# Block-diagonal attention products as 64-token blocks on two row groups, with quarters done in pairs

**Profiler page.** How to read it: one execution, slowest core, us unless ns; L and a number is a source line. 1 busy time by engine, 2 the same in 40 slices (tenths; PEclk the granted TensorE clock), 3 DMA queues, 4 the chain that set the end, 5 groups by cost and what they waited for, 6 DMA issues and landing times. The chain is left out here.

```text
span 836.7 us, 16471 instructions
## 1 busy us (share of the span) xinstructions
PE 783.0 (94%) x5261; PEld 699.5 (84%) x5261; DVE 605.3 (72%) x1563; ACT 581.4 (69%) x1080; POOL 298.3 (36%) x335
## 2 busy tenths in 40 slices
PE   8697899999999999999999999999999999999765
PEld 6487798988989898898989898898889889897655
DVE  4776769687776869687676968777685978767371
ACT  3745768686876869686776868687686967677242
POOL 3213425243342515243341524334251533434012
PEclk9889999999999999999999999999999999999888
DMA  5311212212130211213120221212021121313012
GB/s 180 130 51 28 82 28 72 76 46 101 33 113 14 88 45 46 101 33 113 33 88 25 75 71 46 101 33 101 22 85 50 46 101 33 113 26 97 25 39 89
DMA packets 25581, 56.07 MB, mean 67 GB/s; under 512 B 3861, under 2 KB 12629, under 8 KB 25560
## 3 DMA queue, kind: packets, MB, share of 16 engines
q0 software_dynamic: 9920, 32.88, 13.0%
q1 hardware_dynamic: 15640, 22.93, 8.6%
HBM read 26.34 MB, written 29.46 MB: 67 GB/s over the span
## 5 line engine op out<-in xcount | busy, mean ns | idle before, releaser
L405 POOL TENSOR_TENSOR rstd<-arg,neg_half 128x4 f32<-128x4 f32 x48 | 64.6, 1345 | 300.4 <-DVE arg L798 300.4
L586 ACT ACTIVATE act<-ps,early 128x256 f32<-128x256 f32 x128 | 53.5, 469 | 57.6 <-PE ps L281 52.5
L279 PE MATMUL ps<-ys_hi,w_hi 128*128 128x256 f32 x256 | 76.2, 298 | 10.2 <-DVE ys_lo L836 10.2
L787 DVE BATCH_NORM_STATS2 stats<-ps 128x6 f32<-128x256 f32 x64 | 24.4, 423 | 79.5 <-PE ps L281 79.5
L888 DVE TENSOR_TENSOR gate<-ps,gate 128x512 f32<-128x512 f32 x64 | 44.3, 691 | 47.7 <-PE ps L1255 47.3
L428 POOL DMA_INDIRECT by_rank<-rec,slot x64 | 65.9, 1029 | 28.9 <-issue 16.4
L1214 PE MATMUL ps<-w_hi,hid_hi 128*128 128x256 f32 x256 | 72.6, 283 | 3.6 <-DVE hid_lo L841 3.6
L396 POOL DMA_INDIRECT rows<-in_table,ids_now x68 | 67.2, 988 | 19.1 <-issue 18.3
L280 PE MATMUL ps<-w_o_hi,v_or_gated_lo 128*128 128x256 f32 x256 | 73.6, 288 | 0.0
L279 PE MATMUL ps<-w_o_hi,v_or_gated_hi 128*128 128x256 f32 x256 | 73.6, 287 | 0.0
L609 ACT ACTIVATE v_or_gated_hi<-gate 128x512 fp32r<-128x512 f32 x64 | 40.0, 625 | 48.2 <-DVE gate L888 48.2
(11 more groups left out here) (181 smaller groups left out, 2649.8 us busy)
## 6 DMA issues: line engine op xcount, KB each, us to landing
sel<-by_rank SPq DMA_DIRECT2D x16, 514.0 KB, 3.7
out<-rec SPq DMA_DIRECT2D x16, 512.0 KB, 2.9
rec<-in_w_w SPq DMA_DIRECT2D x4, 512.0 KB, 6.9
rows<-in_table,ids_now POOLq DMA_INDIRECT x68, 3.8
by_rank<-rec,slot POOLq DMA_INDIRECT x64
late<-in_late SPq DMA_DIRECT2D x1, 640.0 KB
v<-in_w_v SPq DMA_DIRECT2D x1, 512.0 KB, 3.4
v<-in_w_g SPq DMA_DIRECT2D x1, 512.0 KB, 4.5
```

Of the source, the lines that this page charges most:

```text
L279: eng.matmul(o, lhs[0], rhs[0], start=start, stop=False, skip_group_check=shared)
L405: done(pool.tensor_tensor(rstd[i][:, :], arg[i][:, :], neg_half[:, :], ALU.pow), f"rstd{i}")
L586: done(sc.activation(act[:, g % 2, TOP * (f % 2):TOP * (f % 2) + TOP], ps[:, 5 + 2 * (g % 2), half(f)], ACT.Gelu_apprx_tanh, bias=b_1[:, f ...
```

**Timings so far.**

- median of 3 runs: 836.88 us (836.15 to 838.11)
- profiled execution: 838.47 us, span 836.7 us
- TensorE matmuls, busy: 783.0 us, 94%
- TensorE weight loads, busy: 699.5 us, 84%
- VectorE, busy: 605.3 us, 72%
- ScalarE, busy: 581.4 us, 69%
- GpSimd, busy: 298.3 us, 36%
- fp32 products with `attnT`: 512 records: 67.4 us
- mean granted TensorE clock: 0.977

**Reference program.**

```python
def reference(x, emb_0..3, proj_0..3, ...):           # x: 16 x 512 token ids
    # token embedding: 4 vocabulary ranges, widths 256, 64, 16, 4, each with its projection to 256
    h = tok(x) * 256 ** 0.5
    h = h + attn(_layernorm(h))
    h = h + ffn(_layernorm(h))
    return h

def attn(x):                                            # groups of 64 tokens
    x = _ln(x, ln1_w, ln1_b)
    qk = _silu(x @ Wqk.T + bqk)                         # 64 wide
    v = _silu(x @ Wv.T + bv)                            # 512 wide
    heads = qk[..., None, :] * gamma + beta
    quad_q, lin_q, quad_k, lin_k = map(_rope, (heads[..., i, :] for i in range(4)))
    quad_att = jnp.einsum('bgid,bgjd->bgij', qq, qkk) / G + bias
    attn = jax.nn.relu(quad_att) ** 2                   # 64 x 64 for each group
    quad_out = jnp.einsum('bgij,bgje->bgie', attn, vg)
    lin_kv = jnp.einsum('bgnd,bgne->bde', lk, vg) / n   # over the whole sequence
    lin_out = jnp.einsum('bgnd,bde->bgne', lq, lin_kv)
    gate = _silu(x @ Wg.T + bg)
    out = (gate * (quad_out + lin_out)) @ Wo.T + bo
    return _ln(out, ln2_w, ln2_b)

def ffn(y):                                             # the 256 best of 512 tokens
    scores = jnp.einsum('bsd,d->bs', y, w_router)
    top_scores, top_idx = jax.lax.top_k(scores, 256)
    selected = take(y, top_idx)
    processed = gelu(selected @ W1 + b1) @ W2 + b2      # 256 -> 1024 -> 256
    return y.at[top_idx].add(sigmoid(top_scores) * processed)
```

**Patch.**

`attnT` holds only the 64 by 64 blocks: rows 0 to 63 the even group of a tile, rows 64 to 127 the odd one. Each tile's product becomes two of 64 rows and 64 columns, one on each half of the rows, and the two write into different banks. A quarter so takes two banks (4 and 5, or 6 and 7), each with 256 columns; the linear part is split into two matmuls of 256 columns to match. `outs`, one quarter at a time, becomes `lins` and `quads`, two quarters at a time. The transposed selected rows move from bank 7 to bank 2, and the transposed embedding rows of tile 2 from bank 7 to bank 2. The token numbers are copied into the records before the step's `add_ln2b` instead of ahead of the scatter. The order of the steps on TensorE, ScalarE and VectorE is rearranged to match, and the second normalization's tail on VectorE is done in three sweeps. ScalarE's reordering, which has no new operation, is left out of the diff.

```diff
-        attnT = sb("attnT", [P, TILES, P])
+        attnT = sb("attnT", [P, TILES, GROUP])
...
+        lq_blocks = [x[:, :].rearrange("p (t g x) -> p g t x", t=TILES, g=2) for x in lq]
+        OUT_BANKS = (4, 6)
+
+        def out_ps(e):
+            bank = OUT_BANKS[e % 2]
+            return ps[:, bank:bank + 2, 0:TOP].rearrange("p g (t x) -> p g t x", t=TILES)
+
+        ROWS_BANK, V_BANK = (7, 0, 2, 0), (2, 3, 5, 7)
...
+            def put_token(b):
+                scattered(pool, b - 1)
+                done(pool.tensor_copy(rec[:, :, TOKEN].bitcast(I32), token_rows[:, bass.ds(b * TILES, TILES)]), "token")
+
             def scatter(b):
-                after(pool, "base", b)
-                after(pool, "slot", b)
-                after(pool, "weight", b)
-                done(pool.tensor_copy(rec[:, :, TOKEN].bitcast(I32), token_rows[:, bass.ds(b * TILES, TILES)]), "token")
-                after_apart(pool, ("token", b, 0))
+                after_apart(pool, ("token", b, 0), ("weight", b, 0), ("base", b, TILES - 1), ("slot", b, 0))
                 for t in range(TILES):
...
+                if not first:
+                    put_token(b - 1)
                 add_ln2b(b)
                 if not first:
                     scatter(b - 1)
...
-                    done(ve.scalar_tensor_tensor(attnT[r, :, r], pre[r, :, :], 0.0, pre[r, :, :],
+                    done(ve.scalar_tensor_tensor(attnT[r, :, :], pre[r, :, :], 0.0, pre[r, :, :],
...
-                done(ve.tensor_tensor(gate[:, e, :], ps[:, 2 if e % 2 == 0 else 4, :], gate[:, e, :], ALU.mult), "prod")
+                g = gate[:, e, :].rearrange("p (t g x) -> p g t x", t=TILES, g=2)
+                done(ve.tensor_tensor(g, out_ps(e), g, ALU.mult), "prod")
...
+                take_lk(b)
+                if not first:
                     make_slot(b - 1)
-                take_lk(b)
+                split_lq(b)
                 take_quad(b)
-                split_lq(b)
                 if more:
                     rows_lo(b + 1, 0)
                 mask_quad(b)
+                split_kv(b)
                 if more:
                     rows_lo(b + 1, 1)
-                split_kv(b)
                 gate_out(b, 0)
                 gate_out(b, 1)
                 split_gated(b, 0)
                 if more:
                     rows_lo(b + 1, 2)
+                    h_stats(b + 1, 0)
                 gate_out(b, 2)
-                if more:
-                    h_stats(b + 1, 0)
                 split_gated(b, 1)
                 if more:
                     rows_lo(b + 1, 3)
@@ -1029,9 +1053,9 @@
                 if more and not first:
                     take_ys(b - 1)
                 split_gated(b, 2)
+                split_gated(b, 3)
                 if more:
                     h_stats(b + 1, 1)
-                split_gated(b, 3)
...
-                after(pe, "prod", b - 1)
+                after(pe, "ys_lo", b - 2)
...
+                    if not (isinstance(b, int) and b == BATCHES - 1):
+                        after(pe, "prod", b + 1)
...
-            def outs(b, e):
-                bank = 2 if e % 2 == 0 else 4
-                if e == 1:
-                    after(pe, "rank", b - 1)
-                if e == 0:
+            def lins(b, p, more=True):
+                if p == 0:
                     after(pe, "kv_hi", b)
                     after(pe, "kv_lo", b)
                     after(pe, "lq_lo", b)
-                    after(pe, "attn", b)
-                if e >= 2:
-                    after(pe, "prod", b, e - 2)
-                for i in range(2):
-                    pe.matmul(ps[:, bank, :], kv[i][:, tok(e)], lq[i][:, :], start=(i == 0), stop=False,
-                              skip_group_check=True)
-                for t in range(TILES):
-                    m = pe.matmul(ps[:, bank, tok(t)], v[:, t, tok(e)], attnT[:, t, :],
-                                  start=False, stop=True, skip_group_check=True)
-                done(m, "out_ps")
+                    if more:
+                        after(pe, "rows_lo", b + 1, 0)
+                    after(pe, "rank", b - 1)
+                    after(pe, "act", b - 2)
+                    after(pe, "final", b - 2)
+                else:
+                    after(pe, "prod", b, 1)
+                for e in (2 * p, 2 * p + 1):
+                    for g in range(2):
+                        for i in range(2):
+                            pe.matmul(out_ps(e)[:, g, :, :], kv[i][:, tok(e)], lq_blocks[i][:, g, :, :],
+                                      start=(i == 0), stop=False, skip_group_check=True)
+
+            def quads(b, p):
+
+                after(pe, "attn", b)
+                for e in (2 * p, 2 * p + 1):
+                    for t in range(TILES):
+                        for g in range(2):
+                            r = slice(GROUP * g, GROUP * g + GROUP)
+                            m = pe.matmul(out_ps(e)[:, g, t, :], v[r, t, tok(e)], attnT[r, t, :],
+                                          start=False, stop=True, skip_group_check=True)
+                    done(m, "out_ps")
...
-                vs(b, (0, 1))
-                if not first and not second:
-                    ff2(b - 2, (1, 2))
+                vs(b, (0,))
+                vs(b, (1,))
                 if first:
                     pe.wait_ge(s_wlo, SPLIT["g"])
                 vs(b, (2,))
                 if not first and not second:
+                    ff2(b - 2, (1,))
+                    ff2(b - 2, (2,))
                     ff2(b - 2, (3,))
                 vs(b, (3,))
                 gates(b, 0)
@@ -1323,17 +1364,14 @@
                 kvs(b)
                 if more:
                     rows_T(b + 1, 1)
+                    rows_T(b + 1, 2)
                     embed_mm(b + 1, 0)
-                    rows_T(b + 1, 2)
+                lins(b, 0, more)
+                quads(b, 0)
+                if more:
                     embed_mm(b + 1, 1)
-                outs(b, 0)
-                outs(b, 1)
-                if more:
-                    rows_T(b + 1, 3)
-                outs(b, 2)
-                if more:
-                    embed_mm(b + 1, 2)
-                outs(b, 3)
+                lins(b, 1)
+                quads(b, 1)
                 if last:
                     selected_T(b - 1, more=False)
                     ff1(b - 1, 0)
@@ -1343,16 +1381,19 @@
                         ff1(b - 1, g)
                     ff2(b - 1, (0, 1))
                     return
+                rows_T(b + 1, 3)
+                embed_mm(b + 1, 2)
                 if not first:
                     selected_T(b - 1)
                 embed_mm(b + 1, 3)
                 if not first:
                     ff1(b - 1, 0)
-                    ff1(b - 1, 1)
                 if first:
                     pe.wait_ge(s_wlo, SPLIT["o"])
                     pe.wait_ge(s_bias, 6)
                 project(b, 0)
+                if not first:
+                    ff1(b - 1, 1)
                 z_T(b + 1, 0)
                 if not first:
                     ff1(b - 1, 2)
```

More of the change, by code:

```diff
@@ L206, in build @@
         s_set = sem("s_set")
-        s_attn_set = sem("s_attn_set")
         s_warm = sem("s_warm")
@@ L313, in build @@
         FIRST_ROWS, FIRST_H = (0, 5, 6, 7), (1, 2)
-        ROWS_BANK, V_BANK = (7, 0, 7, 0), (2, 3, 5, 7)
+        lq_blocks = [x[:, :].rearrange("p (t g x) -> p g t x", t=TILES, g=2) for x in lq]
[4 more added lines that the diff above has]
+        ROWS_BANK, V_BANK = (7, 0, 2, 0), (2, 3, 5, 7)
         WARMING = 16
@@ L445, in _ @@
             gather(0)
-            pool.memset(attnT[:, :, :], 0.0).then_inc(s_attn_set, 1)
             root(0, 0)
@@ L477, in _ @@
             root(2, BATCHES - 1)
+            put_token(BATCHES - 1)
             scatter(BATCHES - 1)
@@ L579, in take_ys @@
                 after(sc, "ys_ps", b)
-                done(sc.activation(ys[0][:, :, :], ps[:, 7, :].rearrange("p (c n) -> p c n", c=DC), ACT.Copy), "ys_hi")
+                done(sc.activation(ys[0][:, :, :], ps[:, 2, :].rearrange("p (c n) -> p c n", c=DC), ACT.Copy), "ys_hi")
             def gelu(b, g):
@@ L615, in lq_hi, with take_kv @@
                     done(sc.activation(o, heads[0:QK, 0, :], ACT.Copy), "lq_hi")
[L617 to L620, removed]
+            def take_kv(b, i):
+                if i == 0:
+                    after(sc, "kv_ps", b)
+                    after(sc, "out_ps", b - 1)
+                    done(sc.activation(kv[0][:, :], ps[:, 3, :], ACT.Copy), "kv_hi")
+                    return
                 after(sc, "kv_hi", b, 0)
@@ L649, in step @@
                 take_qk(b)
+                take_v(b, (0,))
                 scale_heads(b, 0)
-                take_v(b, (0, 1))
-                v_hi(b, (0, 1))
+                v_hi(b, (0,))
+                take_v(b, (1,))
+                take_v(b, (2,))
+                v_hi(b, (1,))
                 if not first:
```

(96 more changed lines are left out.)

**Predicted.** TensorE was taken to bound the kernel: 1.6 us from paired records plus 0.16 us from switches, together 1.8 us in 16 steps, 28 us; less 0.4 us a step, 22 us remain, giving 815 us, between 799 and 836.

**After the run.** The edit hardly moved the run time (+0.25%).

The kernel after the change takes 840.01 us (median of 20 runs, 839.14 to 842.86), the kernel before 838.12 us in the same comparison. The ratio is 1.0025, with a 95% interval from 1.0013 to 1.0036: 0.25% slower. The forecast was 815 us.

What follows compares the result with a forecast made beforehand.

Steps and rivals of the forecast that it cites:

- That TensorE sets the time: Middle step: TensorE busy 48.2 of 49 us, so a microsecond of matmul time removed is nearly one off the step.
- That the two row groups run together: Attention stretch: half-length records on alternating row groups overlap, as fp32 records and transposes did before, starting 0.01 to 0.02 us apart.
- That a pair of half-size records takes half the time: Attention products with attnT: if pairs overlap, a quarter's 0.81 us become 0.41 us, saving 1.6 us a step.
- The estimate of 0.4 us a step given back: Allowance per step for switching row groups, pairs not reaching half the time, and the second pair's wait on the first.
- That the linear parts keep their columns: Linear part of each quarter: 16 matmuls of 256 columns replace 8 of 512, the columns unchanged.
- The saved switches between fp32 and split products: Quarters done in pairs save two of four fp32 switches of 0.08 us, 0.16 us a step.
- The strongest way to the other side: Doubled 128-column weight loads don't overlap between row groups: 64 half records a step take 4.5 us, not 3.2; about 856 us; slower 0.18.

**Why the prediction was wrong.**

The main cause: the block products halved the columns that stream through TensorE, and these did not set the pace alone. In a full fp32 product with `attnT` the load of 128 weight columns takes 0.11 us a record, and the streaming of 128 columns takes no longer and runs at the same time. Cutting the streamed side to 64 columns leaves the load as long as it was, and splitting the rows in two doubles the number of loads. The two row groups then win that back by running together, and nothing more. With the new order kept and the full products put back, the kernel took 830.17 us, 0.9928 of the kernel before (0.9907 to 0.9949), while with the block products it took 1.0025 of it. The block form so costs about 1% (1.0025 / 0.9928 = 1.010, some 8 us), and the rest of the change gains 0.7%.

**That TensorE sets the time** held. It is busy for 48.4 of 49 us after the change, and 0.6 us more in each of 32 attention stretches (the same products, one row group after the other) made the kernel about 20 us slower. Time taken out came back in part only: with half the weight columns each of the 32 stretches lost 0.85 us, 27 us together, and the kernel 17 us, because TensorE then waited longer for the selected rows (10.2 us in all instead of 2.2).

**That the two row groups run together** held. The records start in pairs 7 ns apart, and with products twice as wide (128 columns on 64 rows) 32 records took 1.98 us; one after the other their products alone would be 3.4 us, at the 0.11 us that such a product took.

**That a pair of half-size records takes half the time** is the step that failed. The prediction said: if pairs of half-length records overlap as well, a quarter's 0.81 us become 0.41 us, 1.6 us a step. It took a record's pace for the length of its product. A record has two lengths, and only the product was halved. The runs show the other one. Moving columns doubled: 1.98 us for 32 records, against 1.93. Weight columns halved: 1.08 us. A row group working alone: a record every 0.112 us with 128 weight columns and every 0.058 us with 64, though both stream 64 columns. The term was forecast at -1.6 us a step. From the first record to the last, two quarters measure 1.73 us in blocks and 1.67 us in full products, so the term is zero at best. (The 0.10 us a record in the prediction is 0.81 us divided by eight; from start to start the records were 0.112 us apart, and only the step behind the last one was short, 0.03 us.)

The rows that the prediction relied on could not tell the two lengths apart. The fp32 records on rows 64 to 127, 0.11 us apart, had 128 weight columns and 128 moving ones. The transposes that ran beneath them have 128 weight columns and 64 moving ones, and they are the exception in this trace. They start 0.063 us apart (426.720, 426.783, 426.845), with loads on record for 0.139 us where the loads of the products have 0.188:

```profile
L1227 PEld LDWEIGHTS ps<-early,heads x4: 134/139/140, 426.6 to 426.8; 64*128 64x128 f32 x4
L1227 PE MATMUL ps<-early,heads x4: 222/222/271, 426.6 to 426.8; 64*128 64x64 f32 x4
```

Two things follow. What was measured for the products does not hold for transposes, whose loads are quicker; transposes of 128 moving columns (token rows, on all 128 rows) are 0.109 us apart. And they speak against a rival in the run with half the weight columns: that run also wrote only half the output partitions, but the transposes write all 128 and still follow each other at 0.063 us. No run took the two apart for products.

The length of a load record is the sign to read. On 64 rows, for products with 128 weight columns, products with 64, and these transposes, it is 0.188, 0.135 and 0.139 us, and the time from record to record is 0.112, 0.058 and 0.063 us: the difference is 0.076 to 0.077 us each time. In the profile before, the load records of the products with `attnT` last 0.191 us in the mean, and they still last 0.188 us after the change, as nothing in it shortens them. The busy times there, 67.0 us for these loads and 67.4 us for the products, are a weaker sign, since overlapping records fill such a sum whichever of the two sets the pace.

The Trainium skill has the load in "TensorE: Matmul & The Clock Gate", section "LDWEIGHTS (loading the stationary operand)": its time goes with its columns, about P / 1.2 ns, and not with its rows. An estimate from that page of the Trainium skill is 107 ns for 128 columns and 53 ns for 64. The fp32 products of this case agree with both, 0.112 and 0.058 us; the transposes do not, 0.063 us for 128 columns. The section "Part 3: Packing small matmuls — row/col tiling" of the same page of the Trainium skill promises side by side products on separate row groups, about 4 ns apart at their starts; here it is 7 ns. That each group's pace is the longer of load and stream comes from the runs.

**The estimate of 0.4 us a step given back** was too small. Of its reasons, the wait of the second pair of quarters for the gated first pair hardly counts, 0.8 us in the kernel, and alternating between the row groups shows no price beside the 0.112 us of a pair. But going into the 64-row products costs 0.09 us (0.21 us from the last linear product to the first block record, where its neighbours are 0.12 us apart) and coming out 0.17 us where an embedding product follows (0.20 us from the last block record to the next product, 0.03 us with full products); where transposes follow, coming out costs 0.15 us (0.09 ahead of the first, 0.06 ahead of the second). Twice a step that is 0.5 us. The records themselves take 0.06 us more in each stretch, because the second pair starts 0.16 us after the first and all others at 0.11 us. Together it makes 0.62 us a step. "TensorEngine Tiling (Array Packing)" of the Trainium skill, section "Tiling Modes", says that changing the tiling mode drains TensorE; the runs agree that such a change has a price, 0.24 to 0.26 us for in and out together.

**That the linear parts keep their columns** held, but the prediction put their split at nothing, and it costs 0.06 us a step: products of 256 columns follow each other at 0.119 us, so two take 0.238 us where one of 512 columns took 0.230, eight times a step. With it the account of the block form comes to 0.68 us a step, against 0.74 us measured: a step took 48.18 us with the block products and 47.44 us with the full ones.

**The saved switches between fp32 and split products** were forecast at 0.16 us a step. Together with the wait in front of the third embedding product, which the new order took away (4.3 us in all before, 0.9 after), they fit the 0.38 us a step by which the new order with full products beats the kernel before: 0.16 + 3.4 / 16 = 0.37. No run took these two apart, nor the moved token copy. Another part of what the order gains lies ahead of the steady steps: the first bias product of the feed-forward layer starts at 119.77 us instead of 123.25. Why is open.

**The strongest way to the other side** was named as twice the weight loads, not overlapping, 856 us. It looked at the right instruction with the wrong mechanism. The loads of the two groups do overlap: a group alone needs 0.112 us for each, two groups together deliver two in 0.112 us. Each load is simply as long as before. The result lies between that and the forecast, and outside the range because the whole saving was missing.

**What to carry to other kernels.**

A run of TensorE products has two lengths, the weight load, which goes with the weight columns, and the stream, which goes with the moving columns. Every run here fits a pace that is the longer of the two: with 128 weight columns on 64 rows the load sets it for 64 and for 128 moving columns of fp32, and in the linear parts, with the same 128 weight columns, the stream sets it (0.12 us for 256 columns, 0.23 for 512). Before cutting a product down, ask which of the two the cut shortens. Where the other is as long, halving one gives nothing, and splitting the rows doubles the loads and only breaks even.

Weights of 64 channels would not have saved this change either. The run with them did only half the channels in 0.93 us from first record to last, so all channels would take about 1.9 us, an estimate, against 1.67 us for the full products. What a 64-row record leaves free is the stream: twice the moving columns cost 0.05 us in a stretch, which helps only where one set of weights serves more columns. When a change mixes a new form with a new order, time them apart: here one gained 0.7% and the other lost 1%.

**What the runs showed of the hardware.**

- Two row groups of 64 rows load weights and multiply at the same time, with starts 7 ns apart. Each keeps its own pace: 0.112 us a record with 128 fp32 weight columns, 0.058 us with 64.
- With 128 weight columns, 64 or 128 moving columns on 64 rows go at nearly the same pace (1.93 and 1.98 us for 32 records).
- fp32 transposes load 128 weight columns faster than fp32 products: they start 0.063 us apart with 64 moving columns, and 0.109 us apart with 128.
- Products issued for one row group after the other overlap in part: the second group's first record started at 398.586, 0.50 us after the first group's first, before the first group's eight were through. Alternating them is better: 1.93 us instead of 2.54.
- Going from 128-row products to 64-row products and back costs 0.24 to 0.26 us.
